# Q and K split into two fp32r parts instead of three bf16 parts, with heads packed into row strips of the TensorE array

## What was changed

Q and K are cut into two parts of type fp32r instead of three of bf16, so that the products take 4 x 8 = 32 rows in place of 72; the maxima stay in three parts (35 rows with them). For the exp pass two heads lie in rows 0 to 63 and 64 to 127 of the operands; their two matmuls follow each other, and the mask's matmuls come after both. For the max pass four heads lie in four quarters of 32 rows, in buffers QB and KB of their own layout. The third part's cast on ScalarE and subtraction on GpSimd go away; a load takes two or four DMA issues instead of one.

```diff
@@ -39,9 +39,12 @@
 CW = 512
 NC = T // CW
 TC = CW // P
-NPART = 3
+NPART = 2
 SK = NPART * NPART * DK
-SKM = SK + NPART
+MPART = 3
+SKM = SK + MPART
+RT = 64
+NU2 = P // RT
 VW = 2 * DK
 E = 8
 F = 512
@@ -55,8 +58,11 @@
 
 UNITS = [(c, j) for c in range(NC) for j in range(TC * (c + 1))]
 UNIT_AT = {u: q for q, u in enumerate(UNITS)}
-MOUT0 = 16 * NC
+MTURNS = 2
+MOUT0 = 16 * MTURNS
 NU = len(UNITS)
+KIN, QIN, MIN, BIN = 16 * NU2, 16 * NU2, 16 * NU2, 16 * HG
+PARTS_IN = 16 * NU2 * (NPART + 1)
 NPAIR = 2 * NU
 
 
...
@@ -154,9 +160,9 @@
             return ctx.enter_context(nc.semaphore(name))
 
 
-        qparts = nc.dram_tensor("qparts", [NC, NPART, DK, H, CW], BF16, kind="Internal").ap()
-        kparts = nc.dram_tensor("kparts", [NC, DK, NPART, H, CW], BF16, kind="Internal").ap()
-        mparts = nc.dram_tensor("mparts", [NC, NPART, H, CW], BF16, kind="Internal").ap()
+        qparts = nc.dram_tensor("qparts", [NC, NU2, NPART, DK, H // NU2, CW], F32, kind="Internal").ap()
+        kparts = nc.dram_tensor("kparts", [NC, NU2, DK, NPART, H // NU2, CW], F32, kind="Internal").ap()
+        mparts = nc.dram_tensor("mparts", [NC, MPART, H, CW], F32, kind="Internal").ap()
         attn_raw = nc.dram_tensor("attn_raw", [NG - 1, P, T], F32, kind="Internal").ap()
         recips = nc.dram_tensor("recips", [(NG - 1) * HG, T], F32, kind="Internal").ap()
         slot_x = nc.dram_tensor("slot_x", [MT * P, D], F32, kind="Internal").ap()
...
@@ -191,25 +197,24 @@
         ones = sb("ones", [P, P])
         causal = sb("causal", [P, CW])
         zeros = sb("zeros", [P, D])
-        minus_one = sb("minus_one", [NPART, CW], BF16)
+        minus_one = sb("minus_one", [MPART, P])
         Vp = sb("Vp", [P, NT, H, VW])
         rest = sb("rest", [P, 2, CW])
-        QA = sb("QA", [P, NC, HG, CW], BF16)
-        KA = sb("KA", [P, NC, HG, CW], BF16)
-        QB = sb("QB", [P, NC, HG, CW], BF16)
-        KB = sb("KB", [P, NC, HG, CW], BF16)
+        QA = sb("QA", [P, NC, HG // NU2, CW])
+        KA = sb("KA", [P, NC, HG // NU2, CW])
+        QB = sb("QB", [P, NC, CW])
+        KB = sb("KB", [P, NC, CW])
         VA = sb("VA", [P, NT, HG, VW])
         probs = sb("probs", [P, 2, HG, CW])
         junk = sb("junk", [P, 3, CW], BF16)
 
-        QP = W2[:, :].bitcast(BF16)[:, 0:NC * NPART * CW].rearrange("p (c a n) -> p c a n", c=NC, a=NPART)
-        KP = probs[:, :, :, :].rearrange("p b h n -> p (b h n)").bitcast(BF16)[:, 0:NC * NPART * CW].rearrange(
-            "p (c a n) -> p c a n", c=NC, a=NPART)
+        QP = W2[:, :].rearrange("p (c a n) -> p c a n", c=NC, a=NPART)
+        KP = probs[:, :, :, :].rearrange("p b h n -> p (b h n)").rearrange("p (c a n) -> p c a n", c=NC, a=NPART)
         mpart = sb("mpart", [P, HG, NT, NC])
         mfull = sb("mfull", [P, NC, HG * TC])
         mrest = sb("mrest", [P, NC, HG * TC])
-        msplit = sb("msplit", [P, NC, NPART, HG * TC], BF16)
-        mturn = sb("mturn", [NPART * HG * TC, NC, P], BF16)
+        msplit = sb("msplit", [P, NC, MPART, HG * TC], BF16)
+        mturn = sb("mturn", [MPART * HG * TC, MTURNS, P])
         orow = xnT[:, :].rearrange("p (c n) -> p c n", c=NC)
...
@@ -265,6 +268,13 @@
         def group(g):
             return bass.ds(g * HG, HG)
 
+        def pairs(g):
+            return bass.ds(g * (HG // NU2), HG // NU2)
+
+        def strip(h, rows):
+
+            return slice(RT * (h % NU2), RT * (h % NU2) + rows)
+
         block = ctx.enter_context(nc.Block())
 
...
@@ -272,24 +282,41 @@
         def _(sp):
             def load_k(dst, g, p, done):
 
-                sp.dma_start(dst[0:SK, p, :, :].rearrange("r h n -> r (h n)"),
-                             kparts[p, :, :, group(g), :].rearrange("k j h n -> (k j) (h n)").unsqueeze(0)
-                             .to_broadcast([NPART, NPART * DK, HG * CW])).then_inc(done, 16)
+                for u in range(NU2):
+                    src = kparts[p, u, :, :, pairs(g), :].rearrange("k a q n -> (k a) (q n)")
+                    sp.dma_start(dst[RT * u:RT * u + SK, p, :, :].rearrange("r q n -> r (q n)"),
+                                 src.unsqueeze(0).to_broadcast([NPART, NPART * DK, HG // NU2 * CW])).then_inc(done, 16)
 
             def load_q(dst, g, p, done):
 
-                sp.dma_start(dst[0:SK, p, :, :].rearrange("r h n -> r (h n)"),
-                             qparts[p, :, :, group(g), :].rearrange("i k h n -> (i k) (h n)").unsqueeze(1)
-                             .to_broadcast([NPART * DK, NPART, HG * CW])).then_inc(done, 16)
+                for u in range(NU2):
+                    src = qparts[p, u, :, :, pairs(g), :].rearrange("b k q n -> (b k) (q n)")
+                    sp.dma_start(dst[RT * u:RT * u + SK, p, :, :].rearrange("r q n -> r (q n)"),
+                                 src.unsqueeze(1).to_broadcast([NPART * DK, NPART, HG // NU2 * CW])).then_inc(done, 16)
+
+            def load_kb(g, p, done):
+
+                for h in range(HG):
+                    src = kparts[p, h % NU2, :, :, bass.ds(g * (HG // NU2) + h // NU2, 1), :]
+                    sp.dma_start(KB[SK * h:SK * h + SK, p, :], src.rearrange("k a q n -> (k a) (q n)").unsqueeze(0)
+                                 .to_broadcast([NPART, NPART * DK, CW])).then_inc(done, 16)
+
+            def load_qb(g, p, done):
+
+                for h in range(HG):
+                    src = qparts[p, h % NU2, :, :, bass.ds(g * (HG // NU2) + h // NU2, 1), :]
+                    sp.dma_start(QB[SK * h:SK * h + SK, p, :], src.rearrange("b k q n -> (b k) (q n)").unsqueeze(1)
+                                 .to_broadcast([NPART * DK, NPART, CW])).then_inc(done, 16)
 
             def load_m(g, p, done):
 
-                sp.dma_start(QA[SK:SKM, p, :, :].rearrange("a h n -> a (h n)"),
-                             mparts[p, :, group(g), :].rearrange("a h n -> a (h n)")).then_inc(done, 16)
+                for u in range(NU2):
+                    src = mparts[p, :, group(g), :].rearrange("a (q u) n -> a u q n", u=NU2)[:, u, :, :]
+                    sp.dma_start(QA[RT * u + SK:RT * u + SKM, p, :, :], src).then_inc(done, 16)
 
             def store_m(g, s):
                 sp.dma_start(mparts[s, :, group(g), :].rearrange("a h (i n) -> a (h i) n", n=P),
-                             mturn[:, s, :]).then_inc(m_out, 16)
+                             mturn[:, s % MTURNS, :]).then_inc(m_out, 16)
 
             def store_o(g, c):
...
@@ -309,22 +336,24 @@
 
             for k in range(NC + 1):
                 if k < NC:
-                    sp.wait_ge(p3_ok, 2 * k + 1)
-                    for j in range(NPART):
-                        sp.dma_start(kparts[k, :, j, :, :], KP[:, k, j, :]).then_inc(parts_out[k], 16)
-                    sp.wait_ge(p3_ok, 2 * k + 2)
-                    sp.dma_start(qparts[k].rearrange("i k h n -> (k h) i n"), QP[:, k, :, :]
-                                 ).then_inc(parts_out[k], 16)
+                    sp.wait_ge(r1_ok, 2 * k + 1)
+                    for u in range(NU2):
+                        for a in range(NPART):
+                            sp.dma_start(kparts[k, u, :, a, :, :], KP[u::NU2, k, a, :]).then_inc(parts_out[k], 16)
+                    sp.wait_ge(r1_ok, 2 * k + 2)
+                    for u in range(NU2):
+                        sp.dma_start(qparts[k, u].rearrange("b k h n -> (k h) b n"), QP[u::NU2, k, :, :]
+                                     ).then_inc(parts_out[k], 16)
                 if k:
-                    sp.wait_ge(parts_out[k - 1], 64)
-                    load_k(KB, 0, k - 1, kb_in[k - 1])
-                    load_q(QB, 0, k - 1, qb_in[k - 1])
+                    sp.wait_ge(parts_out[k - 1], PARTS_IN)
+                    load_kb(0, k - 1, kb_in[k - 1])
+                    load_qb(0, k - 1, qb_in[k - 1])
             for s in range(NC - 1):
                 if s == NC - 2:
                     ffn.sp_first(sp, slot_x, route)
 
                 sp.wait_ge(m_mm, last_block(FIRST_ITEMS, 0, s) + 1)
-                load_q(QB, 1, s, qb_in[s])
+                load_qb(1, s, qb_in[s])
                 if s:
                     sp.wait_ge(m_red, turn_at(FIRST_ITEMS, 0, s - 1) + 1)
                     store_m(0, s - 1)
...
@@ -449,13 +480,6 @@
                 nc.gpsimd.tensor_tensor(rstd[:, TC * k:TC * k + TC], var_eps[:, TC * k:TC * k + TC],
                                         minus_half[:, 0:TC], ALU.pow).then_inc(rstd_ok, 1)
             route.pool_constants(pool)
-
-            for n in range(2 * NC):
-                dst = (KP, QP)[n % 2]
-                pool.wait_ge(p2_ok, n + 1)
-                nc.gpsimd.tensor_tensor(dst[:, n // 2, 2, :], rest[:, n % 2, :], dst[:, n // 2, 1, :],
-                                        ALU.subtract).then_inc(p3_ok, 1)
-
             def place_v(g, p):
 
                 nc.gpsimd.tensor_copy(VA[:, p * TC:(p + 1) * TC, :, :],
...
@@ -519,13 +543,11 @@
                 act.wait_ge(xt_ps, k + 1)
```

(38 more changed lines are left out.)

## What the kernel has to compute

```python
xn = layernorm(x)
Q, K, V = einsum('bsm,qhkm->qbhsk', xn, w_qkv)          # 16 heads, d_k = 8
scores = where(causal, einsum('bhsk,bhtk->bhst', Q, K) / sqrt(8), -inf)
attn = einsum('bhst,bhtk->bhsk', softmax(scores), V)
s = einsum('bsd,md->bsm', attn_cat, w_o)
out = x + s * silu(ffn(xn))                             # ffn: top-2 of 8 experts, F = 512
```

## Where the time went without the edit

| what | value |
|---|---|
| median of three runs | 699.73 us |
| the profiled execution, span | 694.0 us |
| busy: TensorE matmul, VectorE, ScalarE, GpSimd | 89%, 70%, 53%, 20% |
| chain that ended last: TensorE, GpSimd, VectorE, ScalarE | 75%, 7%, 6%, 4% |
| of it: sum over V (line 791), scores (line 767), maxima (line 752) | 19%, 17%, 17% |
| scores with 512 columns (line 767), mean of a record | 392 ns |
| maxima with 512 columns (line 752), mean of a record | 427 ns |
| VectorE reduction of 512 columns (line 661), mean | 684 ns |
| ScalarE exponential of 1024 columns (line 579), mean | 1023 ns |
| longest wait of the scores, at a turn of the loop, two times | 8.4 us |

### Its profile

The page is one execution under the profiler, slowest core; times in us unless marked ns, Lnnn a source line. Parts: engine busy times, 40 slices in busy tenths (PEclk is TensorE's granted clock), DMA queues, the critical chain, the costliest instruction groups (busy, mean ns, idle before and its releaser), DMA issues.

```text
span 694.0 us, 13282 instructions
## 1 busy us (share of the span) xinstructions
PE 619.3 (89%) x3859; PEld 281.4 (41%) x3860; DVE 484.6 (70%) x1194; ACT 366.5 (53%) x505; POOL 140.8 (20%) x204
## 2 busy tenths in 40 slices
PE   4849969999996997899979999978999999999996
PEld 2612127888884332232323333223333324333343
DVE  7599955444442786479738888854888887885684
ACT  2500234555553565366636666653665666677673
POOL 5347792000000177100000000000000003430110
PEclk9855559999997899699969999996999999999898
DMA  7469501111113244111021111020111102202011
GB/s 224 155 214 293 168 26 48 48 46 49 46 43 99 87 120 116 33 34 54 19 71 52 65 55 56 31 59 31 57 60 55 62 25 74 64 1 54 1 32 30
DMA packets 41089, 49.61 MB, mean 71 GB/s; under 512 B 4587, under 2 KB 31355, under 8 KB 40835
## 3 DMA queue, kind: packets, MB, share of 16 engines
q1 hardware_dynamic: 32243, 38.05, 17.6%
q10 hardware_dynamic: 6736, 6.56, 3.1%
q0 software_dynamic: 2048, 4.20, 2.5%
HBM read 33.90 MB, written 14.84 MB: 70 GB/s over the span
## 4 chain that ended last, share of the span: by engine, by line
PE 75%; POOL 7%; issue 6%; DVE 6%; ACT 4%; DMA 2%; SPq 0%; DVEq 0%; ACTq 0%; POOLq 0%
PE psO L791 19%; PE psS L767 17%; PE psM L752 17%; PE psO L1212 5%; POOL slot_x L1028 4%; ACT probs L579 3%; PE psS L1174 3%; PE psS L1175 3%; PE psS L1176 3%; PE psS L772 2%; PE psM L1203 2%; POOL W L1092 2%; DVE junk L664 2%; DMA QA<-mparts 1%; PE psM L706 1%
## 5 line engine op out<-in xcount | busy, mean ns | idle before, releaser
L579 ACT ACTIVATE probs<-psS 128x1024 f32<-128x1024 f32 (+3 forms) x320 | 270.4, 895 | 180.4 <-PE psS L767 95.4
L661 DVE TENSOR_REDUCE mpart<-psM 128x1 f32<-128x512 f32 x384 | 242.3, 684 | 57.8 <-PE psM L752 57.6
L752 PE MATMUL psM<-KB,QB 72*128 72x512 bf16 (+3 forms) x640 | 219.8, 390 | 17.5 <-DVE mpart L664 8.3
L767 PE MATMUL psS<-QA,KA 75*128 75x512 bf16 (+3 forms) x640 | 181.5, 361 | 26.0 <-issue 14.1
L791 PE MATMUL psO<-probs,VA 128*16 128x512 f32 (+3 forms) x1280 | 147.1, 532 | 0.0
L752 PEld LDWEIGHTS psM<-KB,QB 72*128 72x128 bf16 x640 | 55.8, 100 | 197.1 <-DVE mpart L661 87.4
L664 DVE CUSTOM_DVE_ANT_0 junk<-psM,causal 128x128 bf16<-128x128 f32 (+3 forms) x256 | 114.6, 488 | 28.1 <-PE psM L752 26.0
L767 PEld LDWEIGHTS psS<-QA,KA 75*128 75x128 bf16 x640 | 61.0, 101 | 78.6 <-ACT probs L579 21.3
L1318 POOL DMA_INDIRECT W<-slot_y,rt_si x32 | 30.7, 958 | 139.4 <-DMA slot_y<-ff_y 129.9
L1236 DVE TENSOR_TENSOR probs<-probs,psS 128x512 f32<-128x512 f32 x39 | 26.8, 687 | 37.4 <-PE psS L1176 33.2
L772 PE MATMUL psS<-behind,identb 128*128 128x128 bf16 x256 | 51.6, 230 | 0.0
(11 more groups left out here) (165 smaller groups left out, 502.7 us busy)
## 6 DMA issues: line engine op xcount, KB each, us to landing
QB<-qparts SPq DMA_DIRECT2D x19, 288.0 KB
KB<-kparts SPq DMA_DIRECT2D x16, 288.0 KB
KA<-kparts SPq DMA_DIRECT2D x16, 288.0 KB
QA<-qparts SPq DMA_DIRECT2D x16, 288.0 KB
attn_raw<-xnT SPq DMA_DIRECT2D x12, 256.0 KB, 2.4
slot_x<-zeros SPq DMA_DIRECT2D x1, 2496.0 KB, 11.7
ff_xg<-slot_x SPq DMA_DIRECT2D x39, 64.0 KB, 1.8
slot_y<-ff_y SPq DMA_DIRECT2D x39, 64.0 KB, 1.5
```

The lines of the kernel that those rows point to most:

```text
L579: nc.scalar.activation(probs[:, q % 2, 2 * p:2 * p + 2, 0:w], psS[:, 2 * p:2 * p + 2, 0:w], ACT.Exp, scale=SCALE).then_inc(s_exp, 1)
L661: nc.vector.tensor_reduce(out=mpart[:, h, i, c:c + 1], in_=psM[:, n % 3, :], axis=AX.X, op=ALU.max).then_inc(m_red, 1)
L752: nc.tensor.matmul(psM[:, n % 3, 0:w], QB[0:SK, i // TC, h, i % TC * P:(i % TC + 1) * P], KB[0:SK, c, h, 0:w], start=True, stop=True).then ...
L767: last = nc.tensor.matmul(psS[:, h, 0:w], KA[0:SKM, j // TC, h, j % TC * P:(j % TC + 1) * P], QA[0:SKM, c, h, first:CW], start=True, stop= ...
```

## Measured

New time over old: 1.442, so slower.

The kernel after takes 1004.24 us (median of four runs, 1003.08 to 1014.09) against 700.0 us: 1.442 times the time, with a 95% interval of 1.433 to 1.451. It is slower, and by far more than any way that the prediction named. The profiled execution spans 1001.0 us, that of before 694.0 us, and the mean granted clock of TensorE fell from 0.898 to 0.597.

The account below looks back on a forecast made before the run. The prediction took TensorE to decide in attention, needing about 3.1 us per unit against 2.8, partly absorbed by stalls: 25 to 40 us more in the loop, setup a few us either way, about 725 us in sum, between 655 and 775.

Parts of the forecast that it names:

- any way that the prediction named: Whole kernel: 725 us predicted, between 655 and 775; slower by over 1% 0.56, within 1% 0.08, faster by over 1% 0.36.
- slower was likelier than faster: Whole kernel: slower by over 1% given chance 0.56, faster by over 1% 0.36.
- a change of shape empties the array and exposes the next load: Attention loop, TensorE: drain plus exposed load, about 0.1 us each way; six switches per unit for two.
- the two scores of a pair overlap: Attention loop: a pair's two matmuls overlap, yet the pair costs 0.48 us at mean width against 0.36 to 0.43 before.
- VectorE would hold the kernel near 2.35 us per unit if switches were free: Attention loop, other side: no drains or exposed loads, units at 2.35 to 2.5 us, kernel near 655 us; faster 0.36.
- the 25 in the forecast: Attention loop: low end of the 25 to 40 us added, in the forecast sum of about 725 us.
- 25 to 40 us for the loop: Attention loop: 0.2 to 0.3 us more in each of about 130 units that carry maxima.
- the setup would cost a few us either way: Setup: loses casts of GpSimd and ScalarE, gains DMA issues; a few us either way.

## Looking back

### Why the prediction was right on the direction and wrong on the size

Main cause: with the change TensorE's granted clock stays at half, 1.2 GHz of 2.4, for nearly all of attention (0.50 from 226 to about 937 us), because of the shape of the max matmuls: they use 32 of the array's 128 rows, between six changes of shape per unit at which the array runs empty. The kernel went from 700.0 to 1004.24 us. With the max matmuls alone spread over all 128 rows, changes of shape and fp32r kept, it took 767.74 us at a mean clock of 0.896 (before: 0.898). And the old bf16 kernel with its max matmuls alone cut from 72 to 32 rows, which also makes six changes of shape out of two, took 1005.47 us at 0.605.

Point by point:

- That slower was likelier than faster, because a change of shape empties the array and exposes the next load, was right. In the kernel after the load that follows a max matmul or a pair comes 0.71 to 0.73 us after it at half clock, and even in the kernel before a load waits until the strips of the sum over V are through. The Trainium skill has the drain in "TensorEngine Tiling (Array Packing)", Key Properties: changing the tiling mode, not just the tile, drains TensorE. The trace agrees, by these 0.71 to 0.73 us for a lone matmul, as long as for two that overlap. The direction does not hang on the clock alone, as the kernel was still slower than before with the mean clock back (767.74 us); most of the loss does.
- That the two scores of a pair overlap was right: 0.72 us for a pair in two halves against 0.96 us for a pair over 75 rows, both at half clock. At full clock, in the last group once its maxima were done, a pair with 512 columns took 0.43 us up to the mask's load (940.93 to 941.36 us), as long as two matmuls in a row at 0.22 us each before. So the gain of the overlap went into the exposed load and the drain, as the prediction had it (0.48 us at mean width, a little high).
- That VectorE would hold the kernel near 2.35 us per unit if switches were free never came into play: a unit took 5.2 us on average (208 us for 40), and VectorE worked half of the time.
- The step that failed: the sum took every duration at the clock of the kernel before, 725 us in all, and never asked whether the changed matmuls would still be granted it. Most of the loss is that step: 236 of the 304 us came back (1004.24 to 767.74 us) with the max matmuls on 128 rows and the clock mostly at 1.00. The other 68 us are more than the 25 in the forecast, which took the low end of its own 25 to 40 us for the loop. Without any row strips, with fp32r, new loads and setup kept, 28 us were left (728.09 us); the scores in halves, with the switches that they bring, made it some 40 us more (767.74 less 728.09), a part of that again through the clock (mean 0.896 against 0.922).
- That the setup would cost a few us either way was a little low, at 9 us: the first scores start at 231.0 us instead of 222.3 us, behind a chain of load issues that now ends at 224.3 us instead of 215.0.

What went ahead of the clock's return in the kernel after was the end of the max pass. The last max matmul starts at 931.78 us; with pairs of scores and sums over V alone the clock rises some 5 us later, seen as the pairs getting shorter (start us, length us):

```profile
931.78 0.79 PE L773 MATMUL psM<-KB,QB 32*128 32x512 f32 x1
...
932.50 1.22 PE L788 MATMUL psS<-QA,KA 35*128 35x512 f32 x4
...
935.49 1.22 PE L788 MATMUL psS<-QA,KA 35*128 35x512 f32 x4
...
938.24 0.73 PE L788 MATMUL psS<-QA,KA 35*128 35x512 f32 x4
```

Four scores take 1.22 us at 932.50 and at 935.49 us and 0.73 us at 938.24 us. So the 64-row scores, 35 rows filled in each half and both halves at work together, did not hold the clock down by themselves; the max matmuls, with the four changes of shape per unit that go when they end, did.

Left open: how much of the clock's loss is due to the rows and how much to the switches. With 128 rows and six switches most of it came back (767.74 us), and with 64 rows and mostly two switches too (738.88 us). That the rows count at equal switches is seen in the old bf16 kernel with its max matmuls cut: where the clock had risen in the second pass, at about 558 us, it fell again within some 4 us with 32 and with 33 rows and stayed at 1.00 up to the wait at 605 us with 64. A kernel with 32-row max matmuls and no changes of shape was not run. In the setup max matmuls do follow each other without a change of shape, at the pace of VectorE; there the clock was 0.50 with 72 rows before as with 32 after (75 to 85 us, 9 or 10 of them in 5 us, records busy 5.00 of 5.00 us), so it decides nothing.

### What to carry to other kernels

Before packing small contractions into strips of the array, read the granted clock of a stretch and ask what the new matmuls do to it: work that fills fewer rows can be worth less than nothing when it lengthens every other matmul too, as here the sum over V from 532 to 849 ns. Put matmuls of one shape next to each other, since two in different strips overlap but each change of shape empties the array (at half clock 0.73 us for two max matmuls, 0.71 us for a lone one). When an operation that a change does not touch becomes longer together with those that it does touch, look at the clock first.

### What the runs showed of the hardware that was not expected

- TensorE's records can show it busy 40.00 of 40.00 us while the granted clock is 0.50. The Trainium skill, "TensorE: Matmul & The Clock Gate", Part 1, describes the throttled state as the default, which activity releases. The traces agree on the two levels, 0.50 and 1.00; but the records look equally busy with 32 rows and with 128 (40.00 of 40.00 us at 0.50, 40.00 of 40.00 us at 1.00 with 128 rows), and only the second had the clock.
- The kernel before and the runs all began attention at 0.50, after a wait of TensorE for the first maxima, and where the clock came back it fell again at waits in the loop. The difference lay in getting it back and keeping it: within 12 us of the first scores in the kernel before, some 10 us with max matmuls on 128 rows (231 to about 241 us) and up to 30 us after a turn of the loop (373 to about 402 us), and with 32 or 33 bf16 rows not at all before the max matmuls ended, but for some 4 us of the second pass.
- The clock also fell without a long wait: at about 560 us with 32 and 33 bf16 rows (TensorE busy 1.90 and 1.81 of 2.00 us from there), and at about 289 us with fp32r max matmuls in 64-row halves, where no wait of TensorE in the 10 us before was longer than 0.5 us.
- The same code can run at either level: with 64 bf16 rows per max matmul the loop ran at 0.50 in 440 to 480 us and at 1.00 in 560 to 600 us, with VectorE at 19.76 and 31.61 us of work. At full clock it is by this measure only some 7% behind the kernel before (33.92 us in a full-clock stretch of 40 us), with the same type and six changes of shape in place of two.
